# Softmax weights as fp16 pairs, transposed by DMA instead of on TensorE, in a re-ordered attention loop

### Which function is being tuned?

```python
qkv = hidden_states @ w_qkv
q = qkv[..., :NH * D].reshape(B, S, NKV, G, D)                 # NH, NKV, D = 32, 8, 128; G = 4; S = 1024
k = qkv[..., NH * D:NH * D + NKV * D].reshape(B, S, NKV, D)
v = qkv[..., NH * D + NKV * D:].reshape(B, S, NKV, D)
scores = jnp.einsum('bqhgd,bkhd->bhgqk', q, k) * scale
bias = -slopes[:, :, None, None] * sqrt_dist
bias = jnp.where(rel[None, None] >= 0, bias, -jnp.inf)
attn = jax.nn.softmax(scores + bias[None], axis=-1)
out = jnp.einsum('bhgqk,bkhd->bqhgd', attn, v).reshape(B, S, NH * D)
return out @ w_o
```

### Which lines change?

The softmax weights of a head are held as a pair of fp16 rows, scaled by 2^15: GpSimd writes the high part, VectorE the low part beside it. One DMA per head and unit transposes both parts from SBUF to SBUF. v is held as an fp16 pair, scaled by a bound worked out for each pair of heads (bound_terms, bound, scales), and the product with v takes fp16 operands; the scale is undone where the output is split. The bias pass multiplies the slope in, so the separate multiplication of the minimum is gone. The rows have three slots instead of two sets of four heads. The loop is ordered by units on all engines: in unit n the scores and weights of unit n + 1 are made, and the first unit of the next pair and its projections are made inside the last units of the pair. The weight ring has 2 slots instead of 4, with a separate buffer for the weights of v. The diff, cut:

```diff
+P_SCALE = 2.0 ** 15
...
+O_BANKS = (4, 6)
...
+ROW_SLOT = [h % 3 for h in range(HEADS - 4)] + [0, 1, 2, 1]
+ROW_SLOTS = 3
+SLOT_TOTAL = [ROW_SLOT.count(s) for s in range(ROW_SLOTS)]
...
-    v_hi = place("v_hi", [P, 2, NT, D], F32R)
-    v_lo = place("v_lo", [P, 2, NT, D], F32R)
-    probs_at = at[0]
-    probs = place("probs", [P, 2, G, S], F32)
-    pt_hi = place("pt_hi", [P, PT, G * P], F32R)
-    pt_lo = place("pt_lo", [P, PT, G * P], F32R)
+    v16 = place("v16", [P, 2, 2, NT, D], F16)
+    rows = place("rows", [P, ROW_SLOTS, S], F32)
+    p16 = place("p16", [P, ROW_SLOTS, 2 * S], F16)
+    pt = [place("pt_even", [P, 2 * (NT - 1), G, P], F16), place("pt_odd", [P, 2 * NT, G, P], F16)]
...
+            def turn(it, n, g):
+                h, i = n * G + g, n % NT
+                slot, w, ns = ROW_SLOT[h % HEADS], (n % NT + 1) * P, n % NT + 1
+                sp.wait_ge(p_lo_done, it * HEADS + (h + 1))
+                alone(sp)
+                if g == 0:
+                    sp.wait_ge(pv_done, it * UNITS + (n + 1))
+                    alone(sp)
+                sp.dma_start_transpose(pt[i % 2][:, 0:2 * ns, g, :], p16[:, slot, 0:2 * w]
+                                       ).then_inc(rows_turned[slot], 16)
             for t in range(NT):
...
+            def unit(it, n, final):
+                nxt = n + 1
+                there = nxt < UNITS or not final
+                uses = [r for r in loads_in(n) if not final or r < NU - EARLY_USES]
+                for g in range(G):
+                    if there:
+                        turn(it, nxt, g)
+                    if g == 1 and uses:
+                        load_use(it, uses[0])
+                    if g == 3 and len(uses) > 1:
+                        load_use(it, uses[1])
+                if n == 1:
...
-                def normalise(hd, i, g):
-                    pool.wait_ge(inv_ready, it * (UNITS * G) + ((hd * NT + i) * G + g + 1))
-                    alone(pool)
-                    rows = probs[:, i % 2, g, 0:(i + 1) * P]
-                    pool.tensor_scalar(rows, rows, inv[:, i % 2, g:g + 1], 1.0, ALU.mult, ALU.mult
-                                       ).then_inc(normed, 1)
...
+            def weights_hi(it, n, g):
+                h, i = n * G + g, n % NT
+                slot, w = ROW_SLOT[h % HEADS], (i + 1) * P
+                pool.wait_ge(inv_ready, it * HEADS + (h + 1))
+                alone(pool)
+                pool.tensor_scalar(inv_up[:, i % 2, g:g + 1], inv[:, i % 2, g:g + 1], P_SCALE, 1.0,
+                                   ALU.mult, ALU.mult).then_inc(inv_raised, 1)
+                pool.wait_ge(inv_raised, it * HEADS + (h + 1))
+                if slot_count(h):
+                    pool.wait_ge(rows_turned[slot], it * (16 * SLOT_TOTAL[slot]) + 16 * slot_count(h))
+                alone(pool)
+                pool.tensor_scalar(p16[:, slot, 0:w], rows[:, slot, 0:w], inv_up[:, i % 2, g:g + 1], 1.0,
+                                   ALU.mult, ALU.mult).then_inc(p_hi_done, 1)
+            split_use(0, -5)
+            split_use(0, -4)
...
-                def exponential(hd, i, g):
-                    n = (hd * NT + i) * G + g
-                    act.wait_ge(shift_ready, it * (UNITS * G) + (n + 1))
-                    rows = probs[:, i % 2, g, 0:(i + 1) * P]
-                    nc.scalar.activation(rows, rows, ACT.Exp, scale=consts[:, 2, hd, g:g + 1],
-                                         bias=shift[:, i % 2, g:g + 1],
...
+            def exponential(it, n, g):
+                h, i = n * G + g, n % NT
+                act.wait_ge(s_biased, it * HEADS + (h + 1))
+                e = rows[:, ROW_SLOT[h % HEADS], 0:(i + 1) * P]
+                nc.scalar.activation(e, e, ACT.Exp, scale=-1.0, bias=low[:, i % 2, g:g + 1],
+                                     accum_out=rowsum[:, i % 2, g:g + 1]).then_inc(exp_done, 1)
...
-                                nc.scalar.activation(pt_hi[:, b % PT, :], ps[:, T_BANK + b % 2, :], ACT.Copy
-                                                     ).then_inc(pt_hi_done, 1)
...
-                def bias_and_minimum(hd, i, g, blocks_before):
-                    n = (hd * NT + i) * G + g
-                    dve.wait_ge(s_done, it * (UNITS * G) + (n + 1))
-                    dve.wait_ge(t_done, it * BLOCKS + (blocks_before + 1))
-                    alone(dve)
-                    w, wb = (i + 1) * P, score_width(i)
-                    nb, bank = w // wb, 2 * (g % 2)
-                    dve.tensor_tensor_reduce(
-                        out=probs[:, i % 2, g, 0:w].rearrange("p (b n) -> p b n", b=nb),
-                        in0=ps[:, bank:bank + nb, 0:wb],
-                        in1=sdist[:, S - w:S].rearrange("p (b n) -> p b n", b=nb),
-                        scale=1.0, scalar=3.0e38, op0=ALU.add, op1=ALU.min,
-                        accum_out=low[:, i % 2, g:g + 1]).then_inc(s_biased, 1)
-                    dve.wait_ge(s_biased, it * (UNITS * G) + (n + 3))
-                    dve.tensor_tensor(shift[:, i % 2, g:g + 1], low[:, i % 2, g:g + 1],
-                                      consts[:, 1, hd, g:g + 1], ALU.mult).then_inc(shift_ready, 1)
...
+            def bias_and_minimum(it, n, g):
+                h, i = n * G + g, n % NT
+                dve.wait_ge(s_done, it * HEADS + (h + 1))
+                if last_user(h) >= 0:
+                    dve.wait_ge(p_lo_done, it * HEADS + (last_user(h) + 1))
+                alone(dve)
+                w, wb = (i + 1) * P, score_width(i)
+                nb, bank = w // wb, 2 * (g % 2)
+                dve.tensor_tensor_reduce(
+                    out=halves(rows[:, ROW_SLOT[h % HEADS], 0:w], nb),
+                    in0=ps[:, bank:bank + nb, 0:wb],
+                    in1=halves(sdist[:, S - w:S], nb),
+                    scale=consts[:, n // NT % 2, 1, g:g + 1], scalar=3.0e38, op0=ALU.add, op1=ALU.min,
+                    accum_out=low[:, i % 2, g:g + 1]).then_inc(s_biased, 1)
+            def invert(it, n, g):
+                h, i = n * G + g, n % NT
+                dve.wait_ge(exp_done, it * HEADS + (h + 1))
+                dve.reciprocal(inv[:, i % 2, g:g + 1], rowsum[:, i % 2, g:g + 1]).then_inc(inv_ready, 1)
+            def weights_lo(it, n, g):
+                h, i = n * G + g, n % NT
+                slot, w = ROW_SLOT[h % HEADS], (i + 1) * P
+                dve.wait_ge(p_hi_done, it * HEADS + (h + 1))
+                dve.scalar_tensor_tensor(out=p16[:, slot, w:2 * w], in0=rows[:, slot, 0:w],
...
-                                dve.tensor_tensor(pt_lo[:, b % PT, :], ps[:, T_BANK + b % 2, :],
-                                                  r32(pt_hi[:, b % PT, :]), ALU.subtract).then_inc(pt_split, 1)
...
+                if n == NT + 2 and not final:
+                    bound(it + 1, FILL_BANK)
+                    next_consts(it + 1, A)
+                if i > 0:
+                    out_lo(it, n - 1)
+                if i < NT - 1:
+                    bias_and_minimum(it, n + 1, 0)
+                    bias_and_minimum(it, n + 1, 1)
+                    invert(it, n + 1, 0)
+                    invert(it, n + 1, 1)
+                    weights_lo(it, n + 1, 0)
+                    if not (final and fill_q(hd, i)[1] == N):
+                        project_lo(it, *fill_q(hd, i))
+                    bias_and_minimum(it, n + 1, 2)
+                    weights_lo(it, n + 1, 1)
+                    bias_and_minimum(it, n + 1, 3)
+                    invert(it, n + 1, 2)
+                    weights_lo(it, n + 1, 2)
+                    invert(it, n + 1, 3)
+                    if n > 0:
+                        add_product(it, n - 1, final)
+                    if fill_v(hd, i):
+                        project_lo(it, *fill_v(hd, i))
+                    weights_lo(it, n + 1, 3)
+                    if i == 0:
...
-                def transpose_block(hd, i, s):
-                    b = block_index(hd, i, s)
-                    pe.wait_ge(pt_split, it * BLOCKS + (b + 1))
-                    if b < 2:
-                        pe.wait_ge(proj_split, it * NG + (len(HEAD_GROUPS) + b))
-                    for g in range(G):
-                        if s == 0:
-                            pe.wait_ge(normed, it * (UNITS * G) + ((hd * NT + i) * G + g + 1))
-                        ins = pe.transpose(ps[:, T_BANK + b % 2, g * P:(g + 1) * P],
-                                           probs[:, i % 2, g, s * P:(s + 1) * P], ident[:, :])
-                    ins.then_inc(t_done, 1)
...
-                    p1, p2 = pt_hi[:, b % PT, :], pt_lo[:, b % PT, :]
...
+            def attend(it, n):
+                hd, i = n // NT, n % NT
+                ns, o = i + 1, ps[:, O_BANKS[n % 2], :]
+                for g in range(G):
+                    h = n * G + g
+                    pe.wait_ge(rows_turned[ROW_SLOT[h]], it * (16 * SLOT_TOTAL[ROW_SLOT[h]]) + 16 * (slot_count(h) + 1))
```

(264 more changed lines are left out.)

583 lines of the change are left out of this document (288 added, 295 removed).

### What does the profiler show before the change?

One profiled execution on the slowest core, in us unless ns is written; L12 is line 12 of the kernel. 1 busy time (PEld: TensorE's weight loads), 2 busy tenths in 40 slices (PEclk: granted clock), 3 DMA queues, 4 the chain that ended last, 5 costly groups with the idle time before them and its releaser, 6 DMA issues.

```text
span 1261.3 us, 21390 instructions
## 1 busy us (share of the span) xinstructions
PE 1214.9 (96%) x6220; PEld 1001.3 (79%) x6220; DVE 834.5 (66%) x1932; ACT 589.3 (47%) x1129; POOL 467.6 (37%) x511
## 2 busy tenths in 40 slices
PE   7999999999999999999999999999999998999998
PEld 3878878878788788787887887878878875777776
DVE  6566657764666577646565776465657769888886
ACT  3355545543555455435554554355545553323212
POOL 2443433234434332344343323443433213444421
PEclk9999999999999999999999999999999999999999
DMA  8110001011100010111000101110000051232132
GB/s 279 44 58 26 17 18 51 1 36 37 58 27 17 18 51 1 36 36 59 27 17 18 51 1 36 36 58 27 17 1 1 1 144 39 65 71 66 50 95 78
DMA packets 93391, 55.71 MB, mean 44 GB/s; under 512 B 29820, under 2 KB 82556, under 8 KB 93276
## 3 DMA queue, kind: packets, MB, share of 16 engines
q1 hardware_dynamic: 90588, 49.45, 13.7%
q10 hardware_dynamic: 2688, 4.84, 1.1%
HBM read 52.17 MB, written 2.10 MB: 43 GB/s over the span
## 4 chain that ended last, share of the span: by engine, by line
PE 79%; DVE 12%; issue 4%; ACT 2%; DMA 1%; POOL 1%; DVEq 0%; ACTq 0%; POOLq 0%
PE ps L1067 17%; PE ps L1069 16%; PE ps L1068 16%; PE ps L1178 9%; PE ps L1189 5%; PE ps L1191 5%; PE ps L1190 5%; DVE znib L976 2%; PE ps L1275 1%; PE ps L1276 1%; PE ps L1277 1%; DVE znib L972 1%; DVE dif L978 1%; DVE act L1018 1%; PE ps L1077 1%
## 5 line engine op out<-in xcount | busy, mean ns | idle before, releaser
L507 POOL TENSOR_SCALAR probs<-probs,inv 128x128 f32<-128x128 f32 (+7 forms) x256 | 195.4, 767 | 525.3 <-DVE inv L886 524.5
L642 ACT ACTIVATE probs<-probs,shift,consts 128x128 f32<-128x128 f32 (+7 forms) x256 | 222.1, 868 | 85.2 <-DVE shift L881 80.2
L926 DVE TENSOR_TENSOR pt_lo<-ps,pt_hi 128x512 fp32r<-128x512 f32 x288 | 196.4, 684 | 33.0 <-ACT pt_hi L668 31.8
L668 ACT ACTIVATE pt_hi<-ps 128x512 fp32r<-128x512 f32 x288 | 169.3, 591 | 54.5 <-PE ps L1178 53.8
L874 DVE CUSTOM_DVE_ANT_0 probs<-ps,sdist 128x128 f32<-128x128 f32 (+7 forms) x256 | 191.9, 750 | 2.0 <-PE ps L1069 1.2
L1178 PE MATMUL ps<-ident,probs 128*128 128x128 f32 x1152 | 174.9, 274 | 7.8 <-DVE pt_lo L926 7.2
L1178 PEld LDWEIGHTS ps<-ident,probs 128*128 128x128 f32 x1152 | 142.2, 140 | 47.4 <-DVE pt_lo L926 9.9
L1067 PE MATMUL ps<-k_hi,q_hi 128*128 128x512 f32 (+4 forms) x384 | 148.9, 388 | 2.8 <-DVE low L874 2.8
L1069 PE MATMUL ps<-k_hi,q_lo 128*128 128x512 f32 (+4 forms) x384 | 131.4, 342 | 0.0
L1068 PE MATMUL ps<-k_lo,q_hi 128*128 128x512 f32 (+4 forms) x384 | 131.2, 342 | 0.0
L1069 PE MATMUL ps<-h_hi,w_lo 128*128 128x512 f32 x320 | 126.2, 395 | 4.0 <-issue 4.0
(11 more groups left out here) (131 smaller groups left out, 2274.7 us busy)
## 6 DMA issues: line engine op xcount, KB each, us to landing
w_raw<-w_qkv_dram SPq DMA_DIRECT2D x80, 256.0 KB, 2.9
wo_raw<-w_o_dram SPq DMA_DIRECT2D x8, 1024.0 KB, 5.3
wmod<-w_mod_dram ACTq DMA_DIRECT2D x4, 1024.0 KB, 9.4
q<-gate_q_dram SPq DMA_DIRECT2D x40, 64.0 KB, 2.3
q<-up_q_dram SPq DMA_DIRECT2D x40, 64.0 KB, 3.5
qd<-down_q_dram SPq DMA_DIRECT2D x10, 256.0 KB, 3.2
x<-x_dram SPq DMA_DIRECT2D x8, 256.0 KB, 3.8
wmod<-w_mod_dram SPq DMA_DIRECT2D x2, 1024.0 KB, 6.5
```

The costliest lines, as they stand in the source:

```text
L507: pool.tensor_scalar(rows, rows, inv[:, i % 2, g:g + 1], 1.0, ALU.mult, ALU.mult).then_inc(normed, 1)
L642: nc.scalar.activation(rows, rows, ACT.Exp, scale=consts[:, 2, hd, g:g + 1], bias=shift[:, i % 2, g:g + 1], accum_out=rowsum[:, i % 2, g:g ...
L668: nc.scalar.activation(pt_hi[:, b % PT, :], ps[:, T_BANK + b % 2, :], ACT.Copy).then_inc(pt_hi_done, 1)
L926: dve.tensor_tensor(pt_lo[:, b % PT, :], ps[:, T_BANK + b % 2, :], r32(pt_hi[:, b % PT, :]), ALU.subtract).then_inc(pt_split, 1)
```

### What were the times without the change?

| | before |
|---|---|
| median of 3 runs | 1265.92 us (1265.52 to 1266.28) |
| span of the profiled execution | 1261.3 us |
| PE busy | 1214.9 us (96%) |
| PEld busy | 1001.3 us (79%) |
| DVE busy | 834.5 us (66%) |
| ACT busy | 589.3 us (47%) |
| POOL busy | 467.6 us (37%) |
| DMA queue q1 | 49.45 MB, 13.7% of 16 engines |
| chain of waits, by engine | PE 79%, DVE 12%, issue 4%, ACT 2% |
| 330 to 615 us: PE, DVE, ACT, POOL busy | 280.23, 176.42, 144.41, 109.23 of 285 us |
| granted clock in that stretch | 1.00 |

### What was predicted before the run?

The prediction took TensorE to set the attention loop's time in the kernel before. From 1266 us it took off 127 for transposes and 6 for pair ends and added 20 for VectorE's order: 1153 us, range 1110 to 1250 us.

### Faster or slower?

The edit cost 2.4% of the run time.

The kernel after takes 1297.97 us (median of 4 runs, 1295.98 to 1298.27) where the kernel before takes 1266.1 us: a ratio of 1.0243, with a 95% interval of 1.0221 to 1.0265. It is slower. The predicted 1153 us is missed by 145 us.

A forecast was written before the change was run, and what follows sets the result against it.

The forecast's parts named there:

- TensorE loses 127 us of transposes: In the attention loop, f32 transposes of the weights leave TensorE: 0.44 us for each of 288 blocks, 127 us saved.
- VectorE's order gives back 20 us: For query tiles 6 and 7, VectorE's latency chain takes 16 to 18 us against about 16 us of products: 20 us lost.
- the price of the bias pass: On VectorE, each head's low part was estimated to cost about what the bias pass does, 1.22 us at 1024 columns.
- VectorE's busy time stays below TensorE's: VectorE loses 196.4 us of pt_lo, gains a low part for each head's row, and stays less busy than TensorE.
- The transposing DMA fits: 75.5 MB of transposes take 380 to 840 us by plain transfer rates, within a loop of about 850 us.
- the strongest way to a slower kernel: Transposing DMA under about 70 GB/s: the queue carries the loop over 1050 us, time near 1330 us; chance of slower 0.22.
- The end of a pair waits less: Preparing the next pair's first tile inside the loop saves about 2 us per pair end, 6 us over three pairs.
- The fp16 product of 512 columns: The product with v on TensorE: no gain counted, as a 512-column fp32r product already passes in 0.23 to 0.24 us.

### Why was the prediction wrong?

The main cause: VectorE's low pass over every row of softmax weights, together with its wait for GpSimd's high pass, made VectorE's round (its work from one unit to the next) longer than TensorE's, so that TensorE lost in waits, and at a lower clock after them, what the removed transposes had cost and more. With the low pass left out, and half the bytes moved, the kernel took 1154.47 us instead of 1297.97; with half the bytes moved alone it took 1300.35 us. So 146 us hang on that pass. The profiles show where they went: without the pass TensorE stood idle for 1153.6 - 1078.4 = 75.2 us, with it for 1294.2 - 1131.4 = 162.8 us, 88 us more; and the same 5076 products took 1131.4 us of busy time instead of 1078.4, 53 us more.

**TensorE loses 127 us of transposes: right.** The transposes of the weights were to leave TensorE, 288 blocks at 0.44 us. One pair of key-value heads, from an eviction of o_hi to the same one a pair later, took 573.97 - 321.46 = 252.5 us before. The 72 blocks of a pair at 0.44 us are 31.7 us, which leaves 220.8 us. Without the low pass a pair took 518.50 - 297.33 = 221.2 us. That the two agree so closely is in part luck: TensorE's busy time in the pair fell by 36.0 us (247.79 to 211.77), more than the transposes, as the fp16 products pass faster too, and its idle time rose by 4.7 us. In the kernel after a pair took 596.76 - 338.08 = 258.7 us. The evictions in the timelines of the kernel before, of the kernel after and of the kernel without the low pass:

```profile
321.46 0.60 ACT L684 ACTIVATE o_hi<-ps 128x512 fp32r<-128x512 f32 x1
573.97 0.60 ACT L684 ACTIVATE o_hi<-ps 128x512 fp32r<-128x512 f32 x1
```

```profile
338.08 0.68 ACT L734 ACTIVATE o_hi<-ps,o_scale 128x512 fp32r<-128x512 f32 x1
596.76 0.68 ACT L734 ACTIVATE o_hi<-ps,o_scale 128x512 fp32r<-128x512 f32 x1
```

```profile
297.33 0.68 ACT L734 ACTIVATE o_hi<-ps,o_scale 128x512 fp32r<-128x512 f32 x1
518.50 0.68 ACT L734 ACTIVATE o_hi<-ps,o_scale 128x512 fp32r<-128x512 f32 x1
```

**VectorE's order gives back 20 us: the step that failed.** The prediction named the mechanism, a latency chain of bias pass, exponential, inverse, high pass and low pass, and put it at 16 to 18 us against 16 us of products, for the two widest query tiles alone. In its place the low pass and what hangs on it measured 146 us. The mechanism was right and the term far too small. The traces show four things that were left out of it; they overlap, and their shares do not add up.

- It left out the small steps of a hand-over. Between an inverse and the high pass stand a scaling of the inverse on GpSimd (0.19 us) and GpSimd's wait for it (0.23 to 0.28 us). With that step moved to VectorE, into its waiting time, the kernel took 1248.71 us, 49 us less, and 1.5% less than the kernel before.
- It took the low pass at the price of the bias pass, 1.22 us at 1024 columns, as if it ran alone. It took 1.28 us alone and 2.33 us where a GpSimd pass over SBUF had started 0.02 us earlier. The Trainium skill's page "SBUF — State Buffer", section "Who interferes with whom", says that a VectorE instruction with two SBUF inputs contends with a GpSimd instruction that reads SBUF. The trace agrees: the low pass reads both inputs from SBUF, while the bias pass reads one from PSUM and took 1.27 us beside a GpSimd pass. Over all 256 rows the low pass was busy for 243.9 us and the bias pass for 203.2 us, so the price was short by about 41 us of VectorE's time. What this costs the kernel was not tried apart.
- It counted two tiles of eight. At those two it was nearly right: the rounds in which the rows of the widest tile are made took 17.2 and 18.6 us in the pair above, from one eviction of o_hi to the next, and about 15.5 us each without the low pass. But of the 37.5 us by which that pair is longer than without the low pass, only 7 us fall on the rounds that make the rows of the two widest tiles and 10 us on the rounds right behind them; 20 us fall on the other rounds. There VectorE's order holds TensorE up as well: ahead of the rows for 384 columns it still had four splits of w_o (2.49 us) and a maximum over the weights of v (1.21 us) to do, and TensorE waited 5.46 us.
**Time and wait of the low pass do not add.** With the low pass cut to 16 columns and its wait kept, the kernel took 1189.44 us, 109 us less than the kernel after. With the pass whole and its wait on GpSimd taken away, it took 1184.05 us, 114 us less. Together that is more than the 144 us that leaving the pass out gave, so neither the time nor the wait alone made the loss: each by itself left 30 to 35 us of it. The reading that fits is that TensorE sets the pace again as soon as VectorE's round is the shorter.

**VectorE's busy time stays below TensorE's: true, and of no help.** VectorE's busy share is 66% before and after, and yet it set the pace: its instructions run in the written order, and it stood idle for 184.1 us ahead of the low passes, with later work behind them. Moving the third head's bias pass ahead of the first low pass, to fill the wait, gave 1317.39 us: VectorE then waited for the scores (52.5 us instead of 4.3), and TensorE longer for VectorE's bias pass (93.6 us instead of 47.6).

**The transposing DMA fits: right.** The prediction had the 75.5 MB of transposes fit beside the loop, and named a queue too slow for them as the strongest way to a slower kernel, near 1330 us. A head's transpose lands in 3.4 to 3.7 us (median), TensorE waits on one once in the loop, for 0.3 us, and with half the bytes moved the time did not fall (1300.35 us against 1297.97). So the kernel came out slower, as that alternative had it, but not for its reason.

**The end of a pair waits less: open.** Making the next pair's first tile inside the loop was to give 6 us. It was not measured apart. Ahead of the loop the kernel after may lose some of it: its first o_hi eviction comes at 78.6 us instead of 69.0, though in the new order scores of the next unit are made before it.

### What carries over to other kernels?

When work leaves the engine that sets the pace, write out the round of the next engine in its own order, with every hand-over, and compare that round with the one of the first engine at every size; a busy share of 66% says nothing of it. Price a pass with the other engine's passes beside it, and keep small steps, such as the scaling of one column, out of a chain that crosses engines. TensorE's idle time can cost more than itself, since its clock can fall: here 88 us more of idle time came with 53 us of longer products.

### What did the runs show of the hardware?

- A DMA that transposes 64 KB to 512 KB of fp16 from SBUF to SBUF lands in 3.4 to 3.7 us (median; 2.6 to 2.7 us at half those sizes), and moving half the bytes of all 256 gave the kernel no time back.
- A VectorE pass with both inputs in SBUF and a GpSimd pass over SBUF got in each other's way, and the one that started second took longer: the low pass took 2.33 us instead of 1.28, the high pass 1.92 us instead of 1.12 (128 x 1024).
- The fp16 product of 512 columns passes a little faster than the fp32r one: 0.21 to 0.22 us from start to start, against 0.23 before. From the timeline of the kernel after:

```profile
403.25 0.38 PE L1361 MATMUL ps<-pt_odd,v 128*128 128x512 f16 x1
403.46 0.38 PE L1362 MATMUL ps<-pt_odd,v 128*128 128x512 f16 x1
403.68 0.38 PE L1360 MATMUL ps<-pt_odd,v 128*128 128x512 f16 x1
```

The prediction had counted nothing for it. Over 864 such products that is some 13 us (an estimate from 0.215 and 0.23 us).
